# The negated mean as one scalar_tensor_tensor, and GpSimd's row scaling as two tensor_scalar

### What is the reference?

```python
Q, K, V = x @ Wq, x @ Wk, x @ Wv
sc = einsum('bld,bmd->blm', Q, K) / sqrt(256)
sc = where(adj == 0, -inf, sc)
w = softmax(sc)                        # rows without an edge: all scores 0
y = x + einsum('blm,bmd->bld', w, V) @ Wo + bo
mu = mean(y, axis=-1)
var = mean(square(y - mu), axis=-1)
x = (y - mu) * rsqrt(var + EPS) * gamma + beta     # input of layer 2, or the output
```

### What was edited?

neg_mean, a 128x2 tile, is made by scalar_tensor_tensor, which multiplies by -1/D and adds a tile of zeros, in place of a tensor_scalar with one operation. VectorE fills the tile of zeros once. GpSimd's `normal` is made by two tensor_scalar, one per chunk of 128x256 with the chunk's column of rstd as scalar, in place of one tensor_tensor over 128x512 with rstd broadcast.

```diff
+        zeros = sb("zeros", [P, LC])
...
             nc.vector.memset(d_eps[:], D * EPS).then_inc(consts_done, 1)
+            nc.vector.memset(zeros[:], 0.0).then_inc(zeros_done, 1)
...
-                    nc.vector.tensor_scalar(neg_mean[old.n2][:], y_sum[old.n2][:], -1.0 / D, None,
-                                            ALU.mult).then_inc(mean_done, 1)
+                    nc.vector.scalar_tensor_tensor(neg_mean[old.n2][:], y_sum[old.n2][:], -1.0 / D, zeros[:],
+                                                   ALU.mult, ALU.add).then_inc(mean_done, 1)
...
+            dve.wait_ge(zeros_done, 1)
             split_a(0)
...
+                    pool.wait_ge(consts_done, 2)
                     wait_items(pool, rstd_done, old)
                     wait_items(pool, centred_done, old)
-                    nc.gpsimd.tensor_tensor(z[:], centred[old.n2][:],
-                                            rstd[old.n2][:].unsqueeze(2).to_broadcast([P, LC, D]),
-                                            ALU.mult).then_inc(normal_done, 1)
+                    for c in range(LC):
+                        last = nc.gpsimd.tensor_scalar(z[:, c, :], centred[old.n2][:, c, :],
+                                                       rstd[old.n2][:, c:c + 1], 0.0, ALU.mult, ALU.add)
+                    last.then_inc(normal_done, 1)
```

More of the change, by code:

```diff
@@ L173, in gnn_two_layers @@
         stored = sem("stored")
-        ident_zero, ident_done, consts_done, gamma_done = (
-            sem(n) for n in ("ident_zero", "ident_done", "consts_done", "gamma_done"))
+        ident_zero, ident_done, consts_done, zeros_done, gamma_done = (
+            sem(n) for n in ("ident_zero", "ident_done", "consts_done", "zeros_done", "gamma_done"))
         w_psum, w_hi_done, w_lo_done = (sem(n) for n in ("w_psum", "w_hi_done", "w_lo_done"))
```

### Where does the old version spend its time?

The page is one execution under the profiler, slowest core; times in us unless marked ns, Lnnn a source line. Parts: engine busy times, 40 slices in busy tenths (PEclk is TensorE's granted clock), DMA queues, the critical chain, the costliest instruction groups (busy, mean ns, idle before and its releaser), DMA issues.

```text
span 426.7 us, 9187 instructions
## 1 busy us (share of the span) xinstructions
PE 415.1 (97%) x2730; PEld 379.2 (89%) x2730; DVE 373.6 (88%) x1100; ACT 283.4 (66%) x839; POOL 329.0 (77%) x356
## 2 busy tenths in 40 slices
PE   7999999999999999999999999999999999999991
PEld 5898999999999999999999999999999999999981
DVE  0679999998999989999999998999998899898886
ACT  3566677676677666667667666776776766676662
POOL 2546788789778788878778987777897887977584
PEclk9999999999999999999999999999999999999999
DMA  8942300333321232332123332122332212000012
GB/s 253 332 154 84 116 2 29 97 101 99 99 73 54 72 98 98 98 98 56 56 85 98 98 98 89 37 70 98 98 98 98 86 50 66 26 25 26 1 51 74
DMA packets 37912, 36.73 MB, mean 86 GB/s; under 512 B 2304, under 2 KB 37888, under 8 KB 37888
## 3 DMA queue, kind: packets, MB, share of 16 engines
q1 hardware_dynamic: 37888, 36.45, 27.4%
HBM read 28.05 MB, written 8.39 MB: 85 GB/s over the span
## 4 chain that ended last, share of the span: by engine, by line
PE 93%; DVE 2%; ACT 1%; DMA 1%; issue 1%; SPq 1%; POOLq 0%; DVEq 0%; POOL 0%; ACTq 0%
PE ps_sv L343 41%; PE ps_h L295 21%; PE ps_o L295 21%; PE ps_pt L284 7%; PE ps_xt L284 3%; DMA xt_in<-in_x_t_dram 1%; DVE y L547 1%; SPq L214 1%; ACT square L426 0%; PE ps_sv L309 0%; DVE neg_mean L552 0%; PE ps_xt L309 0%; ACT prob L442 0%; PE ps_xt L295 0%; POOLq L104 0%
## 5 line engine op out<-in xcount | busy, mean ns | idle before, releaser
L640 POOL TENSOR_TENSOR normal<-centred,rstd 128x512 f32<-128x512 f32 x62 | 64.5, 1040 | 54.8 <-DVE centred L505 52.3
L343 PE MATMUL ps_sv<-hc_hi,xt_lo 128*128 128x512 f32 x256 | 105.4, 412 | 0.1
L343 PE MATMUL ps_sv<-hc_hi,xt_hi 128*128 128x512 f32 x256 | 100.4, 392 | 0.0
L343 PE MATMUL ps_sv<-hc_lo,xt_hi 128*128 128x512 f32 x256 | 100.1, 391 | 0.0
L442 ACT ACTIVATE prob<-ps_sv,neg_max 128x256 f32<-128x256 f32 x128 | 60.9, 476 | 46.6 <-DVE neg_max L531 44.8
L396 ACT ACTIVATE hc_hi<-ps_h 128x512 fp32r<-128x512 f32 x63 | 37.7, 598 | 73.9 <-PE ps_h L295 73.9
L295 PE MATMUL ps_h<-xt_hi,a_lo 128*128 128x256 f32 x252 | 71.4, 283 | 0.7 <-DVE a_lo L466 0.7
L295 PE MATMUL ps_h<-xt_lo,a_hi 128*128 128x256 f32 x252 | 71.3, 283 | 0.0
L295 PE MATMUL ps_o<-v_hi,pt_hi 128*128 128x256 f32 x252 | 71.3, 283 | 0.0
L295 PE MATMUL ps_h<-xt_hi,a_hi 128*128 128x256 f32 x252 | 71.3, 283 | 0.0
L295 PE MATMUL ps_o<-v_lo,pt_hi 128*128 128x256 f32 x252 | 71.3, 283 | 0.0
(11 more groups left out here) (73 smaller groups left out, 1004.2 us busy)
## 6 DMA issues: line engine op xcount, KB each, us to landing
xt_in<-in_x_t_dram SPq DMA_DIRECT2D x32, 256.0 KB, 2.9
adj_in<-in_adj_dram SPq DMA_DIRECT2D x32, 256.0 KB, 3.6
x_in<-in_x_dram SPq DMA_DIRECT2D x32, 256.0 KB, 3.2
out_dram<-x_out SPq DMA_DIRECT2D x30, 256.0 KB, 2.2
w_WqT<-in_L_WqT_dram SPq DMA_DIRECT2D x2, 256.0 KB, 4.4
w_WkT<-in_L_WkT_dram SPq DMA_DIRECT2D x2, 256.0 KB, 4.9
w_WvT<-in_L_WvT_dram SPq DMA_DIRECT2D x2, 256.0 KB, 5.5
w_Wo<-in_L_Wo_dram SPq DMA_DIRECT2D x2, 256.0 KB, 6.2
```

The costliest lines, as they stand in the source:

```text
L343: last = nc.tensor.matmul(ps_sv[it.n2][:, c, :, :], u[:, f, rows], w[:, f, :, :], start=(i == 0), stop=(i == len(terms) - 1))
L640: nc.gpsimd.tensor_tensor(z[:], centred[old.n2][:], rstd[old.n2][:].unsqueeze(2).to_broadcast([P, LC, D]), ALU.mult).then_inc(normal_done, 1)
```

### What were the times without the change?

| what | value |
|---|---|
| measured, median of 3 runs | 427.8 us (427.51 to 428.42) |
| profiled execution, span | 426.7 us |
| PE busy | 415.1 us (97%) |
| DVE busy | 373.6 us (88%) |
| ACT busy | 283.4 us (66%) |
| POOL busy | 329.0 us (77%) |
| PE's waits in all, longest first | ps_xt on POOL ident 1.5 us; ps_h on DVE pt_lo 1.4 us; ps_h on DVE a_lo 0.7 us; ps_xt on the load of WkT 0.3 us |
| GpSimd tensor_scalar of gamma, 128x256 f32, L605 | 406 ns each, 2 in the kernel |
| PE's share of the chain that ended last | 93% |

### What was expected?

TensorE was taken to bound the middle, so only the drain could pay: 0.5 to 0.6 us from the last chain plus 0.1 to 0.2 from earlier scores, 0.6 to 0.8 in sum, giving 427.1 us, range 426.5 to 427.9.

### Did it help?

Run time stayed within half a per cent, up by 0.36%.

The kernel became slower: 429.70 us (median of 6 runs, 429.02 to 430.48) against 428.17 us for the kernel before (median of 6, the first three among them). The ratio is 1.0036, with a 95% interval of 1.0024 to 1.0049, which is 1.0 to 2.1 us. The profiled execution spans 427.9 us, against 426.7 us before.

A forecast was written before the change was run, and what follows sets the result against it.

The forecast's parts named there:

- only the drain can pay: Whole kernel: TensorE is always busy in the middle, so slack freed there on other engines gains nothing; only the end can.
- The drain's gain of 0.6 to 0.8 us: Last slots: neg_mean cut from 0.80 to 0.17 us leaves 0.5 to 0.6; earlier masked scores perhaps add 0.1 to 0.2.
- 0.17 us each time: Every neg_mean, whose old form took 169 to 1062 ns, was expected near 0.17 us in the new form.
- 0.1 to 0.2 us of TensorE's one wait there: Drain: a shorter neg_mean one slot earlier starts masked scores sooner, saving perhaps 0.1 to 0.2 of the 1.4 us wait.
- bad witness: The scalar_tensor_tensor making centred stays within 469 to 487 ns beside the same GpSimd work, so neg_mean in that form would too.
- GpSimd's multiply: GpSimd's normal: one multiply of 1.04 us becomes two of about 0.41 us, 0.2 us less per item, off the path.
- The rival that was named: Each GpSimd tensor_scalar takes over 1 us, x_mid comes late for the transposes, about 432 us; slower by over 0.2%: chance 0.08.

### Why was the prediction wrong?

**The main cause of the slowdown is neither of the two changed instructions, but the address of everything else.** The forecast was 0.7 us faster; the kernel came out 1.53 us slower. The new 128x2 tile of zeros stands near the front of the list of tiles and, with 8 bytes in a partition and 32 in the allocation, moves nearly all of the others by 32 bytes. That alone, with no instruction added, took the kernel from 428.28 to 429.75 us (ratio 1.0027, interval 1.0016 to 1.0039) and made 50 of TensorE's slots (one item each, from the 7th to the 57th) last 314.48 us in place of 313.56. With the whole change in place but the tile allocated last, the time was 428.41 us (ratio 1.0006, interval 0.9997 to 1.0015) and 50 slots took 313.56 us again. The kernel is bound by TensorE, busy for 100.00 of 100 us in the middle, so 37 ns more in 12.560 us for two slots go straight into the time. 33 of them are lost in the score matmuls of 512 columns. These begin a slot up to 236 ns apart and then settle at 227. Before, every second slot settled at its fifth matmul and the others near the tenth; now all do so near the tenth.

**The step that failed outright** was "only the drain can pay", the drain being the last slots, in which TensorE runs out of work. The prediction read from TensorE's 100% and its lack of waits that nothing in the middle could change. That is right for work on the other engines, and it was silent about TensorE's own pace, which the diff touches through the allocation. The sum had no term for it; the term measured +0.92 us in 50 slots.

**The drain's gain of 0.6 to 0.8 us was not there**, because neg_mean did not get shorter. What a short neg_mean would have brought there stays untested. The prediction said that neg_mean as a scalar_tensor_tensor would take 0.17 us each time, since `centred` has the same form and doesn't vary. It also hoped for 0.1 to 0.2 us of TensorE's one wait there, for the low half of the transposed scores; that wait is 1.4 us in both kernels. The kernel after has neg_mean at 160 to 1031 ns, and 0.78 us in the drain, where it had been 0.80. In both kernels 61 of the 64 neg_mean end 15 to 31 ns after the x_mid, x_out or x_bias instruction of GpSimd that was running when they began. For example, with the change GpSimd's x_mid ends at 204.43 + 1.28 = 205.71 us and neg_mean at 204.79 + 0.94 = 205.73:

```profile
204.43 1.28 POOL L653 TENSOR_TENSOR x_mid<-normal,beta 128x512 f32<-128x512 f32 x1
...
204.79 0.94 DVE L554 SCALAR_TENSOR_TENSOR neg_mean<-y_sum,zeros 128x2 f32<-128x2 f32 x1
```

The other three begin with no such instruction running and take 160 ns (169 ns in the old form). `centred` was a bad witness: the traces show that it runs beside GpSimd's two tiny instructions for rstd, and hardly ever beside a large one. The y instruction, which reads one operand from PSUM and one tile from SBUF, does overlap large GpSimd instructions and stays within 464 to 483 ns after. So what holds neg_mean up is met by an instruction that multiplies one tile of SBUF and also by one that reads two tiles of SBUF, and not by y. No run took GpSimd's work away from beside neg_mean, so the cause of its length is read from these times and not shown by an experiment. The Trainium skill, SBUF — State Buffer, section "Who interferes with whom", says that a VectorE instruction with two SBUF inputs, and a tensor_scalar in a two-port mode, share a port pair with GpSimd that one of them holds for its whole instruction. The traces agree, with 580 ns as the median for 128x2 elements and 160 ns as the least; whether the old form ran in a two-port mode, they don't show. The same section says that TensorE never waits for another engine; here TensorE slowed with no other engine's instruction changed, and in the middle, where the time was lost, no trace shows it waiting for one of them. By that page the change from one form to the other trades one way of contending for another.

**GpSimd's multiply**, one instruction of 1.04 us, was forecast to become two of 0.41 us, by the tensor_scalar that scales gamma. The two took 482 ns each and 0.93 us for the pair, so 0.1 us less and not 0.2. It was off the path, as forecast: 50 slots took 313.56 us with and without it. The rival that was named, over 1 us for each of the two and about 432 us in all, did not come about.

**A smaller cost was not forecast either.** With GpSimd's part in the kernel the closing barrier is 0.30 us longer (2.49 to 2.50 us from the last store's issue to the end, against 2.18 to 2.20), in all three traces that have it and in none of the five without. Why GpSimd takes 0.38 us instead of 0.08 between two semaphore instructions there was not tested.

**The sum from the two traces:** +0.92 us in the 50 slots, +0.08 from there to the last store, +0.30 in the barrier, and -0.02 ahead of the 7th slot, together 1.28 us, the difference of the two profiled spans. The measured difference is 1.53 us, with an interval of 1.0 to 2.1. That the part ahead of the 7th slot adds so little is luck: it lasts from 53.67 to 54.44 us in four traces that have the very same instructions.

**What stays open** is the rule behind the addresses. Moving by 64 bytes in place of 32 gave 314.06 us for 50 slots, so the place within 64 bytes isn't it. The score matmuls stream hc and load xt as weights; the projection streams xt and loads a. With a tile of 32 bytes put behind hc_lo, so that a and hc stayed in place and xt and all else moved, 50 slots took 313.90 us, so it isn't the streamed operand's address alone. There the score matmuls got slower and the 256-column matmuls of the projection faster. Nor is it only how far apart the operands lie, since the move by 32 bytes took all the matmul operands but the identity along together. The pace depends on where the tiles lie; by what rule, these runs don't tell.

### What carries over to other kernels?

When one engine is busy all the time, look for what the diff does to that engine's own pace, and count a new tile near the front of the allocation as a change to every tile behind it. Allocate small new tiles last, or add the unused tile alone as a control, before you credit or blame the instruction that uses it. A small VectorE instruction whose time varies by a factor of six, as neg_mean's did here, is probably held up by something: see what ends just before it does, and change its form only to one that the trace shows running unharmed beside the same work.

### What did the runs show that I had not expected?

- The start-to-start distance of 512-column matmuls settles at 227 ns. How many of them start up to 236 ns apart before that depends on where tiles have been allocated, at the same granted clock of 1.00. The pattern repeats to a nanosecond in each turn of the loop. With 32 bytes more behind hc_lo they never settled, and stayed 229 to 235 ns apart. In all, 32 bytes more made 50 slots 0.92 us longer, 64 bytes 0.50 us, and 32 bytes behind hc_lo 0.33 us.
- The 256-column matmuls of the projection kept 120 ns in the kernel before and in the kernel after, but 120 ns wasn't their floor: with 32 bytes more behind hc_lo they started 113 to 120 ns apart, 117 on average.
- GpSimd's part of the change (two instructions of another kind in place of one, with a wait ahead of them) made the closing barrier 0.30 us longer, far away from where they run.
